# Sixteen-row transfers for the head rows of a second attention

## What was changed

The four transfers of a head (each two times 16 rows: for q the same 16 rows twice, for k the high and the low rows) become eight transfers of 16 rows each. The rows fetched and their places in SBUF are the same. The count of arrivals that TensorE waits for goes from five to nine a head.

```diff
+    HEAD_LOADS = 9
     rows_loaded = [sem(f"rows_loaded{h}") for h in range(2)]
...
         if wait is not None:
             sp.wait_ge(*wait)
-        for n in range(2):
-            at = slice(2 * n * HD1, 2 * (n + 1) * HD1)
-            for tile, source in ((q4, scratch[0, n:n + 1, rows, :].to_broadcast([2, HD1, T])),
-                                 (k4, scratch[1, :, rows, :])):
-                sp.dma_start(tile[at, h, :].bitcast(F32), source)\
-                  .then_inc(rows_loaded[h], 16)
+        for n in range(4):
+            at = slice(n * HD1, (n + 1) * HD1)
+            for tile, source in ((q4, scratch[0, n // 2, rows, :]), (k4, scratch[1, n % 2, rows, :])):
+                sp.dma_start(tile[at, h, :].bitcast(F32), source).then_inc(rows_loaded[h], 16)
         sp.dma_start(k4[4 * HD1:KR, h, :].bitcast(F32), alibi_rows).then_inc(rows_loaded[h], 16)
...
                     if b == 0:
-                        pe.wait_ge(rows_loaded[h], 5 * 16 * (J + u // 4) + 5 * 16)
+                        pe.wait_ge(rows_loaded[h], HEAD_LOADS * 16 * (J + u // 4) + HEAD_LOADS * 16)
```

## The computation

```python
q = split_heads(x @ Wq + bq)          # 2 x 16 x 512 x 16
k = split_heads(x @ Wk + bk)
v = split_heads(x @ Wv + bv)
attn = jnp.einsum('bhqd,bhkd->bhqk', q, k) / jnp.sqrt(jnp.float32(HEAD_DIM))
attn = attn + alibi
attn = jnp.where(causal, attn, jnp.finfo(jnp.float32).min)
p = jax.nn.softmax(attn, axis=-1)
out = jnp.einsum('bhqk,bhkd->bhqd', p, v).transpose(0, 2, 1, 3).reshape(Bx, Tx, C)
return out @ Wo + bo
```

## The kernel as it stood

| | us |
|---|---|
| time, median of 3 runs (lowest to highest) | 955.33 (952.96 to 960.89) |
| profiled execution, its own time | 954.52 |
| its span | 952.5 |
| TensorE busy in the span | 847.4 |
| VectorE, ScalarE, GpSimd busy | 516.2, 415.4, 436.3 |

### One profiled run, no edit

One profiled execution on the slowest core, in us unless ns is written; L12 is line 12 of the kernel. 1 busy time (PEld: TensorE's weight loads), 2 busy tenths in 40 slices (PEclk: granted clock), 3 DMA queues, 4 the chain that ended last, 5 costly groups with the idle time before them and its releaser, 6 DMA issues. The chain is left out here.

```text
span 952.5 us, 15853 instructions
## 1 busy us (share of the span) xinstructions
PE 847.4 (89%) x5021; PEld 737.6 (77%) x5021; DVE 516.2 (54%) x1267; ACT 415.4 (44%) x1012; POOL 436.3 (46%) x551
## 2 busy tenths in 40 slices
PE   5689999999999999875657888788899999999998
PEld 4577888888888888774547777676688888888887
DVE  5735666666666666646367668664433333333333
ACT  1216555555555555532345667673322222222222
POOL 6105243342425251266044444451467677676772
PEclk9799999999999999996968889989999999999999
DMA  9002010101101000001511111100010101101001
GB/s 296 2 25 92 1 46 10 35 13 31 29 15 33 11 0 11 1 1 61 198 56 53 52 52 51 52 37 1 3 65 34 66 33 36 63 33 66 33 33 44
DMA packets 21163, 42.22 MB, mean 44 GB/s; under 512 B 2630, under 2 KB 9446, under 8 KB 21128
## 3 DMA queue, kind: packets, MB, share of 16 engines
q1 hardware_dynamic: 21128, 41.79, 12.9%
HBM read 36.40 MB, written 5.37 MB: 44 GB/s over the span
## 5 line engine op out<-in xcount | busy, mean ns | idle before, releaser
L268 POOL TENSOR_SCALAR probs<-probs,recip 128x512 f32<-128x512 f32 (+3 forms) x256 | 133.9, 543 | 370.1 <-DVE recip L252 370.1
L231 ACT ACTIVATE probs<-bank,neg_max 128x512 f32<-128x512 f32 (+3 forms) x256 | 132.9, 526 | 91.0 <-DVE neg_max L246 88.3
L246 DVE CUSTOM_DVE_ANT_0 bank<-bank,mask_row 128x512 f32<-128x512 f32 (+3 forms) x256 | 119.5, 519 | 63.1 <-PE bank L34 31.7
L1535 POOL TENSOR_TENSOR weighed<-gated_up,expert_weight 128x512 f32<-128x512 f32 x64 | 98.6, 1541 | 110.7 <-DVE gated_up L1662 82.2
L1662 DVE TENSOR_TENSOR gated_up<-bank,silu_gate 128x512 f32<-128x512 f32 x64 | 44.2, 691 | 173.3 <-ACT silu_gate L1636 173.3
L1636 ACT ACTIVATE silu_gate<-bank 128x512 f32<-128x512 f32 x64 | 38.4, 599 | 196.4 <-PE bank L34 196.4
L258 DVE TENSOR_TENSOR probs_T_lo<-bank,probs_T_hi 128x512 fp32r<-128x512 f32 (+1 forms) x192 | 108.6, 594 | 22.8 <-ACT probs_T_hi L238 22.7
L214 PE MATMUL bank<-ident,probs 128*128 128x128 f32 x640 | 96.5, 288 | 21.7 <-DVE probs_T_lo L258 20.6
L238 ACT ACTIVATE probs_T_hi<-bank 128x512 fp32r<-128x512 f32 (+1 forms) x192 | 91.2, 533 | 41.4 <-PE bank L214 41.2
L214 PEld LDWEIGHTS bank<-ident,probs 128*128 128x128 f32 x640 | 75.2, 147 | 38.3 <-DVE probs_T_lo L258 32.9
L400 DVE SCALAR_TENSOR_TENSOR qk_T_lo<-bank,biases,qk_T_hi 128x512 fp32r<-128x512 f32 x64 | 47.4, 747 | 37.2 <-ACT qk_T_hi L397 37.2
(11 more groups left out here) (247 smaller groups left out, 2413.0 us busy)
## 6 DMA issues: line engine op xcount, KB each, us to landing
w_raw<-in_w_gate_up SPq DMA_DIRECT2D x16, 512.0 KB, 3.3
qk_raw<-in_w_qk SPq DMA_DIRECT2D x16, 256.0 KB, 2.6
w_raw<-in_w_down SPq DMA_DIRECT2D x16, 256.0 KB, 3.5
q_rows<-head_rows SPq DMA_DIRECT2D x32, 128.0 KB
k_rows<-head_rows SPq DMA_DIRECT2D x32, 128.0 KB
v_raw<-in_w_v SPq DMA_DIRECT2D x8, 256.0 KB, 2.6
expert_v<-in_expert_v SPq DMA_DIRECT2D x2, 1024.0 KB, 8.5
expert_o<-in_expert_o SPq DMA_DIRECT2D x2, 1024.0 KB, 12.3
```

The costliest lines, as they stand in the source:

```text
L231: act.activation(self.probs[u % 2][:, P_AT[q]:P_AT[q] + (q + 1) * P], SCORE_BANK[q], ACT.Exp, bias=self.neg_max[:, u % 2, q:q + 1], scale= ...
L246: dve.tensor_tensor_reduce(SCORE_BANK[q], SCORE_BANK[q], mask_row[:, S - (q + 1) * P:S], -1.0, FLT_MAX, ALU.add, ALU.min, self.neg_max[:, ...
L268: pool.tensor_scalar(row, row, self.recip[:, u % 2, q:q + 1], 1.0, ALU.mult, ALU.mult)\
L1535: pool.tensor_tensor(weighed[:, k % 2, :], gated[:, k % 2, :], weight, ALU.mult)\
```

## A guess before measuring

The prediction took head loads on about two DMA engines to bound the second attention. Waits of 28.3 us, some 4 from the clock and about 2 at the opening made 34: 955.3 - 34 = 921 us, range 911 to 932.

## Timing with the edit

Run time went down by 3.6%.

| | before | after |
|---|---|---|
| time, median of 4 runs, us (lowest to highest) | 955.87 (952.96 to 960.89) | 921.71 (918.79 to 925.87) |
| profiled execution, its own time, us | 954.52 | 925.87 |
| its span, us | 952.5 | 923.7 |

The ratio of the times is 0.9641, with a 95% interval of 0.9579 to 0.9702. The kernel before has one run more here than in the table ahead of the prediction.

A forecast was written before the change was run, and what follows sets the result against it.

The forecast's parts named there:

- The loads set the pace, on two engines: Second attention: head loads set the pace, on about two of sixteen DMA engines; 520 KB a head takes 9.8 us.
- The 28.3 us of waiting for loads go: Second attention: TensorE's scores stand idle 28.3 us until head loads have landed; spreading over sixteen engines removes these waits.
- The clock gives back some 4 us: Second attention: waits also slow the work between them, clock 0.84 against 1.00; some 4 us back over eight pairs.
- such a floor: Second attention: TensorE and VectorE, each busy over 16 us in a pair at full clock, keep it from falling much below.
- About 2 us at the turn of block: Opening of the second attention: a full queue holds an issue for 2.88 us; about 2 us of it should go.
- More issues, up to 7 us a head, still fit: Head loads: issues at most 0.85 us apart, some 7 us a head; heads follow 7.9 us apart, so the queue barely keeps up.

## Looking back

### Why the prediction was right

Forecast were 921 us, within 911 to 932; 921.71 were measured. The main cause: each old transfer, two times 16 rows, ran on two of the sixteen DMA engines, so that a head's 520 KB took about 10 us at 53 GB/s, longer than the 8.3 us in which its two units can be computed; with 16 rows outermost it runs on sixteen engines and is there after about 4 us. Two runs that take size and number of the transfers apart from the outer size of their source show it. Four transfers of the old size with 16 outermost took 919.71 us; eight of half the size with two outermost took 952.85 us in one run, beside 955.59 for the kernel before, and still left TensorE waiting 26.1 us for loads.

Step by step:

- *The loads set the pace, on two engines.* Right. The DMA share was 0.13 with either form that has two outermost, and the page's count of packets under 512 B changes as if each transfer left one small packet for each engine it uses: two with two outermost (2,630 before, 2,758 with 64 such transfers more), sixteen after the change (4,550). The Trainium skill, "DMA: Bandwidth & Descriptors", under "Why a DMA increments its semaphore by 16 and not by 1", says that the number of engines is the largest up to 16 that divides the slowest dimension larger than one on both sides, and that each of them posts its own completion. The packet counts of four kernels here agree with 2 and 16. A head's transfers at 53 GB/s are 10.0 us, not the 9.8 of the forecast, which took a KB as 1,000 bytes; nothing hangs on it.
- *The 28.3 us of waiting for loads go.* Right: none is left. Between the two profiled runs the attention got 33.7 us shorter (202.5 to 168.8 us, from the last store ahead of the first loads to the next block): 4.0 us up to the first scores, 9.9 in the first pair of heads, of which such waits were 9.6, and 19.8 behind it, of which they were 18.7.
- *The clock gives back some 4 us.* Mis-sized: some 1.4 us came back, the 9.9 and 19.8 less the 28.3. The forecast set 17.95 us of TensorE in a pair at clock 0.84 against 16.63 at 1.00, and does not show how these 1.3 us make 4 over eight pairs. The saving itself was larger: from the first scores to the next block TensorE's busy time fell by 10.7 us (144.1 to 133.4), with the granted clock up from 0.87 to 0.93. But its waits for VectorE's low parts rose by 8.2 us (4.7 to 12.9) and other waits by 0.9, so that little of it reached the time. Below the loads lay a chain of engines at 4.15 us a unit, 16.6 us a pair; the forecast had named such a floor, with TensorE and VectorE each busy over 16 us in a pair, but not taken it off this term.
- *About 2 us at the turn of block*, where TensorE's first scores wait until SyncE has issued its last store. Mis-sized the other way: 4.0 us. The wait fell from 6.2 to 2.1 us. The forecast looked at the last store alone, whose issue went from 2.88 to 1.19 us; the four stores together are issued in 1.7 us less (4.64 to 2.91 us). The other 2.3 us came from the first loads ahead of them, where the forecast expected more issue and not less: ten issues took 10.1 us before, and eighteen took 7.9 us after. With the first pair's loads in the old form and the rest new, the kernel took 926.8 us, and that wait was 6.0 us. That a full queue held the store up is not shown. With eight transfers of two times 8 rows no issue there took more than 1.56 us, and the wait was 6.3 us all the same. In the kernel before, after the change and in that run the first scores start 0.44 us after the last store's issue ends: what the wait follows is the time in which SyncE gets all its issues out.
- *More issues, up to 7 us a head, still fit.* The bound held with room: 4.1 us a head, since in the loop an issue of 16 rows mostly takes 0.32 to 0.37 us, where one of two times 16 rows took 0.62 to 0.65. Without any loads in the loop the attention took 169.0 us against 168.8 in the profiled runs, so there the issues and their traffic cost nothing.

That the sum of 34 us met 33.7 in the trace and 34.2 in the medians is in part luck: its largest term was right, and the two wrong sizes cancelled (2.6 us too much, 2.0 too little).

What stays open: which of VectorE and TensorE holds the unit at 4.15 us. A unit of VectorE shows these two idle spells of 0.32 and 0.21 us, and in the stretch from 530 to 547 us TensorE was busy 15.76 us of 17:

```profile
532.43 0.17 DVE L252 RECIPROCAL recip<-row_sum 128x2 f32<-128x2 f32 x1 [0.21 <-ACT probs L231]
532.92 0.69 DVE L258 TENSOR_TENSOR probs_T_lo<-bank,probs_T_hi 128x512 fp32r<-128x512 f32 x1 [0.32 <-ACT probs_T_hi L238]
...
537.07 0.69 DVE L258 TENSOR_TENSOR probs_T_lo<-bank,probs_T_hi 128x512 fp32r<-128x512 f32 x1 [0.32 <-ACT probs_T_hi L238]
```

This is the timeline of VectorE in the changed kernel. Its second and third row are the same step of two units, 4.15 us apart.

### What to carry to other kernels

Look at the DMA share while a kernel waits for loads. Here a flat 0.13 over the whole stage was two engines of sixteen, and the cure was the order of the dimensions of the source, not more or smaller transfers. A low share alone could also be light traffic on all sixteen; the waits for loads and the count of small packets told the two apart. Where a tile is filled from two copies or two parts of the same rows, put the rows outermost and the copies inside; here four such transfers did as well (919.71 us) as eight plain ones (921.71 us). Before adding up waits, ask what runs just below them: here the waits went whole, but most of what TensorE saved on top (10.7 us) turned into waits for VectorE (8.2 us).

### What was not expected of the hardware

The time of an issue on SyncE followed the shape of the transfer and not its bytes: in the loop about 0.63 us for two times 16 rows and also for two times 8 rows, half the bytes; 0.57 for 16 times two rows; 0.32 to 0.37 for 16 rows. In the opening, where issues stand close together, 16 rows took up to 0.42. And some issues behind the first loads were far longer: up to 2.88 us for a store with two times 16 rows in front, against 1.19 for the same store after the change, 1.20 with 16 times two rows in front and 1.56 with two times 8 rows. So the longest issues came where 128 KB went over two engines; what held them is not shown.
